# A graph layer on one core: the edge stage interleaved with the dense stage, one window of edges per four row tiles

### What does this kernel compute?

```python
h = layer_norm(x, gamma, beta)                     # x: 50000 x 512, float32
summed = segment_sum(h[src], dst, 50000)           # 62500 edges, sorted by dst
cnt = segment_sum(ones, dst, 50000)
mean = summed / maximum(cnt, 1)[:, None]
out = relu(mean @ W_l.T + b_l + h @ W_r.T)
result = layer_norm(x + (out + x))
```

### Which lines change?

A round is now two dense steps and one window. Window w has its index list loaded in round w+4, is gathered in round w+5, normalized, summed and multiplied in round w+6, added and rectified in w+7, and stored in w+8; 102 windows and 98 rounds of dense steps give 111 rounds. One window's data has its own buffers (`G`, `XA`, `TA`, `ZG`, `UH`, `UL`, `YA`, `OA`), and PSUM is divided anew: one pair of banks for transposition where two alternated, and one pair for the window. The edge list is transposed on TensorE at the start, so that its scatter fills the dense list in ascending order and a window can be read early; a gather of sums waits for the stores of the steps that its destinations lie in. The difference z(source) - z(destination) is formed whole on VectorE, and TensorE sums that alone; before, TensorE summed both, but for half the columns of every other window. The stored bias is no longer negated. Buffers for the sums go from two to three, and GpSimd's program is laid out without a loop.

```diff
-def run_steps(eng, total, ahead, behind, body):
...
+def run_rounds(eng, last, body):
+    loops = max(LOOP_TO - LOOP_FROM, 0) // BODY
+    for at in range(FIRST, LOOP_FROM):
+        body(at, None)
+    with eng.Fori(0, loops) as reg:
+        for u in range(BODY):
+            body(LOOP_FROM + u, reg)
+    for at in range(LOOP_FROM + BODY * loops, last):
+        body(at, None)
...
+    LAST = max(ROUNDS + 2, NW + 9)
...
-        T = sb("sums", [LANES, UNROLL, PAIR, STATW])
+        T = sb("sums", [LANES, 3, PAIR, STATW])
...
-        PT2, PS2, PL2, PR2 = (two_banks(n) for n in ("pT", "pS", "pL", "pR"))
+        ZT, PL2, PR2, A2 = (two_banks(n) for n in ("pT", "pL", "pR", "pA"))
+        PT, PL, PR, PS = ([b[:, t, :] for t in range(PAIR)] for b in (ZT, PL2, PR2, A2))
+        PU, PA = PS
...
             def step_b(s):                              # TensorE
                 n = s.plus(1)
                 if n.exists():
-                    if n.plus(-2).exists():
-                        pe.wait_ge(b_lo, n.plus(-2).times(1, 1))
+                    if s.exists():
+                        pe.wait_ge(b_lo, s.times(1, 1))
...
+            def summed_differences(w):
+                pe.wait_ge(a_sel, w.times(1, 1))
+                pe.wait_ge(a_diff, w.times(1, 1))
+                for k in range(KC):
+                    last = m_.matmul(chunk(PU, k), chunk(ZG[:, w.slot(2), :], k), SEL[:, :], start=True, stop=True)
+                last.then_inc(a_U, 1)
...
+            def one_round(q, reg):                      # TensorE
+                w5, w6 = window_of(q, reg, 5), window_of(q, reg, 6)
+                first, second = steps_of(q, reg)
+                step_b(first)
+                if w6.exists():
+                    summed_differences(w6)
+                step_b(second)
+                if w6.exists():
+                    window_product(w6)
+                if w5.exists():
+                    dst_columns(w5)
...
+            def minus_difference(w):                    # VectorE
+                wait_alone(dve, a_gx[w.slot(3)], w.turn(3, 16, 16))
+                dve.wait_ge(a_zg, w.times(1, 1))
+                v.scalar_tensor_tensor(out=ZG[:, w.slot(2), :], in0=XA[:, w.slot(3), :],
+                                       scalar=TA[:, w.slot(3), D:D + 1], in1=ZG[:, w.slot(2), :],
+                                       op0=ALU.mult, op1=ALU.subtract).then_inc(a_diff, 1)
...
+                first, second = steps_of(q, reg)        # VectorE, one_round
+                step_b(first, sources_scaled, None, selected, counts_inverted)
+                step_b(second, next_source_stats, low_parts_of_window, totals, window_ends)
...
+                first, second = steps_of(q, reg)        # ScalarE, one_round
+                step_b(first, nothing, sources, root_of_window, out_of_window)
+                step_b(second, high_part, nothing, wide_dst, root_of_sources)
...
+            def gather_window(w):                       # GpSimd
+                idx = IDX[:, w.slot(3), :]
+                wait_alone(pool, a_idx[w.slot(3)], w.turn(3, 16, 16))
+                if w.plus(-2).exists():
+                    wait_alone(pool, a_zg, w.plus(-2).times(1, 1))
+                gather(G[:, w.slot(2), :], x[:, :], idx[:, 0:1], a_gg[w.slot(2)])
+                if w.plus(-3).exists():
+                    wait_alone(pool, a_y, w.plus(-3).times(1, 1))
+                gather(XA[:, w.slot(3), :], x[:, :], idx[:, 1:2], a_gx[w.slot(3)])
+                rows_stored(pool, b_ts, w)
+                gather(TA[:, w.slot(3), :], sums[0:min(GROUP * (ready_step(w.at) + 1), N), :], idx[:, 1:2],
+                       a_gt[w.slot(3)])
...
+            def one_round(q, reg):                      # GpSimd
+                first, second = steps_of(q, reg)
+                if first.exists():
+                    copied_stats(first)
+                if window_of(q, reg, 5).exists():
+                    gather_window(window_of(q, reg, 5))
+                if second.exists():
+                    copied_stats(second)
+                scatter(q, reg)
+                if window_of(q, reg, 8).exists():
+                    scatter_out(window_of(q, reg, 8))
```

More of the change, by code:

```diff
@@ L38, with __init__ @@
 FAR = 1 << 20
+MARGIN = 320
+FIRST, LOOP_FROM, LOOP_TO = -3, 16, 94
 class Step:
-    def __init__(self, at, total, reg=None):
-        self.at, self.total, self.reg = at, total, reg
+    def __init__(self, at, total, per, reg=None):
+        self.at, self.total, self.per, self.reg = at, total, per, reg
     def plus(self, k):
-        return Step(self.at + k, self.total, self.reg)
+        return Step(self.at + k, self.total, self.per, self.reg)
     def exists(self):
@@ L57, in times @@
             return m * self.at + k
-        return self.reg * (m * UNROLL) + (m * self.at + k)
+        return self.reg * (m * self.per) + (m * self.at + k)
     def slot(self, n):
+        assert self.per % n == 0
         return self.at % n
@@ L66, in turn @@
             return m * (self.at // n) + k
-        return self.reg * (m * (UNROLL // n)) + (m * (self.at // n) + k)
-def run_steps(eng, total, ahead, behind, body):
[L73 to L81, removed]
+        return self.reg * (m * (self.per // n)) + (m * (self.at // n) + k)
+def run_rounds(eng, last, body):
[7 more added lines that the diff above has]
+        body(at, None)
 def gnn_kernel(nc, x, src, dst, w_l, b_l, w_r, gamma, beta, out):
@@ L95, in gnn_kernel @@
     MORE = max(E - N, 0)
[L96 to L101, removed]
+    NW = max(-(-MORE // STRIDE), 1)
+    ROWS = NW * STRIDE + WINDOW
+    QB = C // P
+    ROUNDS = NG // 2
+    LAST = max(ROUNDS + 2, NW + 9)
+    PER_BODY = -(-C * BODY // LOOP_TO)
+    QUOTA = [PER_BODY * (u + 1) // BODY - PER_BODY * u // BODY for u in range(BODY)]
+    CPAD = PER_BODY * -(-C // PER_BODY)
+    PER_BLOCK = P * N // E
     SUMW = D + 4
@@ L104, in gnn_kernel, with blocks_for, ready_step @@
     SROWS = LANES * -(-(N + LANES) // LANES)
-    DIFFS = KC // 2 * LANES
     STATW = D + 2
-    assert C <= D
+    assert C <= D and C % P == 0 and NG % 2 == 0 and P * N % E == 0
+    def blocks_for(w):
+        return min(-(-(STRIDE * w + WINDOW + MARGIN) // (P - PER_BLOCK)), C)
+    def ready_step(w):
+        return min(2 * w + 8, NG - 1)
+    for w in range(NW):
+        assert blocks_for(w) <= PER_BODY * (w + 4) // BODY or blocks_for(w) == C and w + 4 >= LOOP_TO
+        assert PER_BLOCK * blocks_for(w) + MARGIN < GROUP * (ready_step(w) + 1) or ready_step(w) == NG - 1
+        assert PER_BLOCK * blocks_for(w) + MARGIN < N - GROUP or ready_step(w) == NG - 1
     dense = nc.dram_tensor("dense_edges", (ROWS, 3), i32, kind="Internal").ap()
@@ L145, in stats, with window_stats @@
                     sb(name + "_sd", [LANES, 2, PAIR]), both[:, :, :, 0], both[:, :, :, 1], both, slots)
[L147 to L152, removed]
+        xs, ys = stats("xst", UNROLL), stats("yst")
+        def window_stats(name):
+            both = sb(name + "_rs_nm", [LANES, 2, 2])
+            return (sb(name + "_bn", [LANES, 2, 6]), sb(name + "_mv", [LANES, 2, 2]), sb(name + "_sd", [LANES, 2]),
+                    both[:, :, 0], both[:, :, 1])
+        gs, ya = window_stats("gst"), window_stats("yat")
+        NB = sb("src_bias", [LANES, 2])
+        IDX = sb("edge_idx", [LANES, 3, 3], i32)
+        NID = sb("node_idx", [LANES, BODY], i32)
+        DCF = sb("dst_f", [LANES, 2])
+        CNT, RC = sb("count", [LANES, 2]), sb("rcount", [LANES, 2])
+        slot_far = sb("slot_far", [LANES, 1])
         lane_no = sb("lane_no", [LANES, 1])
         earlier = sb("earlier", [LANES, LANES])
[L156 to L161, removed]
+        lists = [b[0:P, i, 0:C] for b in (YA, OA, ZG) for i in range(2)]
+        lists += [T[0:P, 2, i, 0:C] for i in range(PAIR)]
+        e_d, e_s, e_next, e_run, e_prev, e_no = (b.bitcast(i32) for b in lists[0:6])
+        f_a, f_b = lists[6:8]
+        f_v, f_nl = (TA[0:P, i, 0:C] for i in range(2))
+        late = sb("late", [P, QB], i32)
         v_sum = sb("v_sum", [P, 1])
@@ L200, in gnn_kernel @@
         b_stage = sem("b_records_staged")
[L201 to L206, removed]
-        a_st = [sem(f"a_out_scattered{i}") for i in range(2)]
[L208 to L213, removed]
+        b_sc = [sem(f"b_scattered{i}") for i in range(BODY)]
+        a_idx = [sem(f"a_idx_in{i}") for i in range(3)]
+        a_gg = [sem(f"a_src_gathered{i}") for i in range(2)]
+        a_gx = [sem(f"a_x_gathered{i}") for i in range(3)]
+        a_gt = [sem(f"a_sums_gathered{i}") for i in range(3)]
+        a_st = [sem(f"a_out_scattered{i}") for i in range(2)]
+        a_bn, a_var, a_sd, a_rs, a_nm, a_nb = (sem("a_src_" + n) for n in ("bn", "var", "sd", "rs", "nm", "bias"))
+        a_prep, a_wide, a_D, a_sel, a_cnt, a_cnt1, a_rc = (
+            sem("a_" + n) for n in ("dst_ready", "dst_wide", "dst_psum", "same_dst", "count", "count1", "rcount"))
+        a_zg, a_diff, a_U, a_hi, a_lo, a_z = (
```

(234 more changed lines are left out.)

484 lines of the change are left out of this document (182 added, 302 removed).

### What did one profiled run look like?

How to read it: one execution, slowest core, us unless ns; L and a number is a source line. 1 busy time by engine, 2 the same in 40 slices (tenths; PEclk the granted TensorE clock), 3 DMA queues, 4 the chain that set the end, 5 groups by cost and what they waited for, 6 DMA issues and landing times.

```text
span 1908.8 us, 37347 instructions
## 1 busy us (share of the span) xinstructions
PE 1776.9 (93%) x9120; PEld 1476.0 (77%) x9120; DVE 1537.5 (81%) x4113; ACT 1350.0 (71%) x2195; POOL 1119.8 (59%) x1309
## 2 busy tenths in 40 slices
PE   3899999999999999999999999998898888888886
PEld 2688888888888888888888888886777777777775
DVE  3888888888888888888888888887787777777776
ACT  2578878888888888888888888886655555555553
POOL 0455555555555555555555555532777777777773
PEclk9899999999999999999999999999999999999998
DMA  4377777777777777777777777776766566666562
GB/s 137 111 242 251 237 246 249 238 249 241 240 250 239 246 250 236 248 245 240 250 238 244 252 236 245 248 239 239 212 184 188 182 182 184 183 184 181 184 184 90
DMA packets 150840, 416.35 MB, mean 218 GB/s; under 512 B 48131, under 2 KB 48756, under 8 KB 150798
## 3 DMA queue, kind: packets, MB, share of 16 engines
q1 hardware_dynamic: 102126, 312.24, 48.1%
q0 software_dynamic: 48672, 103.63, 19.5%
HBM read 186.59 MB, written 233.41 MB: 220 GB/s over the span
## 4 chain that ended last, share of the span: by engine, by line
PE 75%; issue 11%; POOL 8%; DMA 2%; DVE 1%; ACT 1%; POOLq 1%; SPq 0%; ACTq 0%; DVEq 0%
PE pL L1031 10%; PE pL L1032 10%; PE pL L1035 10%; PE pR L1035 10%; PE pR L1032 10%; PE pR L1031 10%; PE pT L1075 5%; PE pS L1075 5%; POOL result L483 3%; PE pS L1114 3%; POOL sums L447 2%; POOL src_rows L447 2%; POOL x_rows L447 1%; DMA result<-out_rows,node_idx 1%; DMA z_src<-in_L_gnn_W_r 1%
## 5 line engine op out<-in xcount | busy, mean ns | idle before, releaser
L429 POOL DMA_INDIRECT dense_edges<-rec_stage x501 | 606.2, 1210 | 286.1 <-issue 188.9
L912 ACT ACTIVATE z_rows<-x_rows,xst_rs_nm 128x511 f32<-128x511 f32 x392 | 298.2, 808 | 157.9 <-DVE xst_rs_nm L613 157.9
L912 ACT ACTIVATE out_rows<-y_rows,yst_rs_nm 128x512 f32<-128x512 f32 x494 | 373.3, 805 | 5.0 <-DMA result<-out_rows 3.7
L1031 PE MATMUL pL<-ws_hi,z_T_hi 128*128 128x512 f32 x784 | 318.3, 406 | 0.0
L1031 PE MATMUL pR<-ws_hi,z_T_hi 128*128 128x512 f32 x784 | 317.4, 405 | 0.0
L1032 PE MATMUL pL<-ws_lo,z_T_hi 128*128 128x512 f32 x784 | 310.0, 395 | 0.0
L1032 PE MATMUL pR<-ws_lo,z_T_hi 128*128 128x512 f32 x784 | 309.5, 395 | 0.0
L637 DVE BATCH_NORM_STATS2 yst_bn<-y_rows 128x6 f32<-128x512 f32 x392 | 270.5, 690 | 6.7
L642 DVE BATCH_NORM_STATS2 xst_bn<-x_rows 128x6 f32<-128x512 f32 x392 | 264.0, 674 | 9.0 <-issue 8.9
L909 ACT ACTIVATE yst_sd<-yst_mv,eps 128x2 f32<-128x2 f32 x247 | 72.4, 293 | 222.5 <-DVE yst_mv L622 222.5
L1035 PE MATMUL pL<-ws_hi,z_T_lo 128*128 128x512 f32 x784 | 214.9, 395 | 0.0
(11 more groups left out here) (138 smaller groups left out, 3738.2 us busy)
## 6 DMA issues: line engine op xcount, KB each, us to landing
pass_b_sums<-sums SPq DMA_DIRECT2D x196, 514.0 KB, 5.4
x_rows<-in_x SPq DMA_DIRECT2D x196, 512.0 KB
result<-out_rows SPq DMA_DIRECT2D x196, 512.0 KB, 5.3
dense_edges<-rec_stage POOLq DMA_INDIRECT x501, 4.4
edge_idx<-dense_edges SPq DMA_DIRECT2D x102, 1.5 KB, 2.5
src_rows<-in_x,edge_idx POOLq DMA_INDIRECT x102, 3.5
x_rows<-in_x,edge_idx POOLq DMA_INDIRECT x102, 3.8
sums<-pass_b_sums,edge_idx POOLq DMA_INDIRECT x102, 3.7
```

Of the source, the lines that this page charges most:

```text
L429: pool.indirect_dma_start(out=dense[:, :], out_offset=bass.IndirectOffsetOnAxis(ap=STG[:, u, j, 3:4], axis=0), in_=STG[:, u, j, 0:3], in_o ...
L912: return a.activation(to, rows, ACT.Identity, bias=st[4][:, slot, t:t + 1], scale=st[3][:, slot, t:t + 1])
L1031: m_.matmul(bank, chunk(hi, k), w_hi[:, k, :], start=start and k == 0, stop=False)
```

### How long did it take before?

| | before |
|---|---|
| median of 3 executions | 1912.04 us (1911.33 to 1912.41) |
| profiled execution | 1911.18 us, span 1908.8 us |
| TensorE matmul busy | 1776.9 us (93%) |
| VectorE busy | 1537.5 us (81%) |
| ScalarE busy | 1350.0 us (71%) |
| GpSimd busy | 1119.8 us (59%) |
| DMA, mean | 218 GB/s |
| chain that ended last | TensorE 75%, issue 11%, GpSimd 8%, DMA 2% |

### Did it help?

New time over old: 1.0763, so slower.

| | before | after |
|---|---|---|
| median | 1912.22 us (1911.33 to 1915.09, 4 runs) | 2058.05 us (2056.40 to 2062.49, 4 runs) |
| ratio | | 1.0763, 95% interval 1.0743 to 1.0784 |
| span of the profiled execution | 1908.8 us | 2054.6 us |
| TensorE matmul busy | 1776.9 us (93%) | 1800.5 us (88%) |
| VectorE busy | 1537.5 us (81%) | 1680.3 us (82%) |

The kernel became 7.6% slower, outside the predicted range. First the chain of work that ended last, as shares by engine and by line, from the page of the changed kernel's profile.

What follows compares the result with a forecast made beforehand. TensorE and VectorE, both full, were to bound the rounds. Start 68 us, 5.5 x 12.9 = 71, 92.5 rounds x 17.3 = 1600, thin last rounds 104 and last stores 5 sum to 1848 us, range 1805 to 1905.

Steps and rivals of the forecast that it cites:

- 92.5 full rounds: Interleaved part: only about 92.5 windows fit beside dense work, at 17.3 us a round, 1600 us in all.
- Bound of the kernel before: Kernel before: dense stage bound by TensorE, busy 100.00 of 100 us; edge stage with TensorE busy 86%, VectorE 76%.
- Work removed and added: Round of two dense steps and a window: at least 16.8 us on TensorE, 16.8 to 17.4 on VectorE.
- VectorE's terms: VectorE per round: two dense steps 11.1 us, window 4.2, difference about 0.5, small operations no longer shared up to 1.
- the 1.15 forecast: TensorE per window: half of the L1114 work remains once one of two sums is dropped, about 1.15 us.
- Both engines are full, and they wait for each other inside the round, so I take 17.3.: Interleaved round: TensorE and VectorE both full, GpSimd (about 14.5 us) and ScalarE (13.4) below; 17.3 us a round.
- The rival: VectorE, in order with some 19 more instructions a round, sets rounds of 18.0 us or more: 1915 us; slower had chance 0.14.
- The tail: After dense work: last nine windows run through some 13 thin rounds, about 8 us each, 104 us, plus 5 for last stores.
- The start: Before the first dense step: 68 us, slightly longer than before for the transposed edge list.

### Why was the prediction wrong?

The main cause of the measured outcome: the load of a window's index list, the gather of its source rows and VectorE's statistics of them form a circle that closes once a round. Behind the statistics VectorE forms the dense step's y, which frees a buffer for the next load of x, and the next list waits behind that load in SyncE's order. The circle took 19.6 us where the engines needed 16.9. The prediction had summed engine work and forecast 17.3 us a round and 1848 us in all; 2058 us was measured, which is 210 us more; 2.3 us in each of the 92.5 full rounds of its sum are 213 us. With the load of the index list moved half a round earlier, and nothing else, the kernel took 1906 us, and VectorE's wait for the gather fell from 150.0 to 7.9 us in all. So the circle costs 152 us, more than the change lost (146 us), and 258 us where VectorE's program has no loop (2076 to 1818).

**Bound of the kernel before.** TensorE at 100% in the dense stage, 86% in the edge stage: right, and 75% of the chain before was TensorE.

**Work removed and added.** Close, with slips. A round was to be at least 16.8 us by TensorE's work and 16.8 to 17.4 by VectorE's. With the circle open and VectorE's loop laid out straight it took 16.9 us, at 99.7% and 97% busy, and the kernel 1818 us, 5% under the kernel before. VectorE's terms, 11.1 + 4.2 + 0.5 + up to 1, add up to 15.8 to 16.8 and not to 16.8 to 17.4; it was busy 16.4 us of the 16.9. On TensorE the 2.56 us for a window's twelve product matmuls stands in none of the rows cited. They took 2.8 us in the changed kernel, and the eight sums 0.9 for the 1.15 forecast, so that the two errors cancel. Shortening the difference by 0.40 us took off another 34 us and left TensorE busy 100% at 16.7 us a round: the path through VectorE was the tighter of two nearly equal bounds.

**"Both engines are full, and they wait for each other inside the round, so I take 17.3."** This step failed. The sum asked how much each engine does and not how far apart, in rounds, a load, its gather and their first reader are. The list was loaded at the end of one round, gathered in the next and read in that same round by an instruction that stands in front of dense work in VectorE's order. The two latencies, 6.7 and 7.0 us, are 13.7 of its 19.6 us, and the sum had no term for either. They had grown, too: the list landed in 2.5 us in the edge stage before, and in 7.4 us behind three transfers of 512 KB just issued on the same queue; the gather took 3.5 us before and 7.0 us here. With the two old latencies in place of 6.7 and 7.0 the circle would have taken some 12 us by my estimate, less than the engines need, and would not have shown.

**The rival: VectorE "loses half a microsecond more to waits", 18.0 us a round, 1915 us.** It named the engine at which the wait shows but not what it waits for, and its size was short: 2.0 us at each of 75 waits for the gather, and 19.6 us a round.

**The restart of the loop.** No term stood for it. At each return to the head of VectorE's loop, once in six rounds, 3.5 to 5.3 us passed in which it waited for nothing that the profile shows. Laying its program out straight removed these waits but gave nothing while the circle stood (2076 us), since the wait for the gather took them over (226 us in all); with the list early it gave 88 us (1906 to 1818). With the list early, 5 jumps in place of 12 gave 48 of the 88 us (1858 us).

**The tail.** For the last windows, which have no dense work beside them, 13 thin rounds at 8 us plus 5 were forecast, 109 us. From the last dense matmul at 1938.7 us to the end it took 116 us, 8.9 to 10.7 us from one window's sum to the next. TensorE's product of a window waits there for VectorE to read the last one out of the single bank, and from 1950 to 2000 us, where TensorE was busy 33.5 of 50 us, its granted clock was 0.70.

**The start.** The first dense matmul came at 63.4 us for 59.5 before: the few microseconds forecast for the transposed edge list.

### What carries over to other kernels?

When stages are interleaved, draw the dependencies that leave a round and come back in a later one, and add up their latencies: a transfer that is issued, used as an index by a second one and read, all within about one round, sets the round as soon as these latencies exceed the engines' work. Take the latencies from a stretch with the same traffic on the same queue, and give the load that starts such a chain slack first: half a round was enough here. To put it ahead of the large transfers on its queue was not tried. Other stops only begin to cost when the circle is open. And look at the head of every loop with a long body: a jump can show there as a wait for nothing, on one engine and not on the next.

### What did the runs show of the hardware?

A jump back of VectorE's loop cost 3.5 to 7.7 us. In the kernel before, its bodies of six dense steps showed waits of 0.3 to 0.4 us at their heads, and those of six edge steps 0.6 us. With a body of six rounds (twelve dense steps and six windows) a jump cost 3.5 to 5.3 us beside the circle and 4.8 to 7.2 us with the circle open, and with a body of twelve rounds 6.6 to 7.7. The Trainium skill, Runtime: NRT & Kernel Launch, section Instruction fetch mechanics, says that instructions are fetched ahead strictly in sequence, and that a taken branch to something outside the small window held forces a fetch before execution goes on. By that rule a long body pays once per jump and straight code nothing; VectorE agrees (with the early list 78.4 us of such waits with 12 jumps, 39.5 with 5, 0.3 with no loop). So does the profile's instruction queue q14, which carried 130, 115 and 98 packets in these three runs. TensorE's loop spans six rounds as well, some 500 matmuls a body, and from 300 to 1500 us of the changed kernel it showed no such wait over 0.3 us; no run here tells why VectorE pays and TensorE does not.

A short pause cost TensorE clock. After it had waited 4.97 us for VectorE, its next eight transpositions took 1.92 us instead of 1.03, and the granted clock from 827 to 832 us was 0.66, a mean over its two levels, 1.2 and 2.4 GHz:

```profile
core 0: us, PE busy (x) PEld busy (x) DVE busy (x) ACT busy (x) POOL busy (x), PEclk, DMA share, GB/s
...
815.00:821.00 6.00, 6.00 (x33) 5.04 (x32) 0.65 (x5) 1.08 (x2) 1.15 (x3) 1.00 0.41 95
821.00:827.00 6.00, 1.03 (x5) 0.62 (x4) 5.73 (x14) 4.37 (x9) 4.03 (x7) 0.71 0.72 220
827.00:832.00 5.00, 5.00 (x24) 4.69 (x24) 4.82 (x13) 3.71 (x8) 4.09 (x4) 0.66 0.60 212
```

A load of 1.5 KB landed in 2.5 us (median) in the edge stage before, where the DMA engines moved 183 GB/s but its own queue carried nothing else, and in 7.4 us when issued behind 1.5 MB on the same queue, at 211 GB/s. In the last 130 us of the changed kernel, where few large transfers are left, the median was 1.6 us. That the queue makes the difference, and not the traffic as a whole, is likely by these numbers; no run separates the two.
